# Layer 0's bias moved from four TensorE products to one product and VectorE adds, with the front and the gates' side work reordered

## What was changed

The layer-0 mixing groups lose their bias product: one product spreads the bias into its own PSUM bank, ScalarE copies it to SBUF, and VectorE adds it to each chunk as it takes the chunk from PSUM into a buffer that the conv uses later. ScalarE makes the high parts from that buffer, GpSimd the low parts. The opening products of ones go from 10 to 6, the loads and the merge products are reordered, the sum of layer 2's adapter weight gets its own product, and GpSimd's work around the gates changes order.

```diff
-WARM = 10
+WARM = 6
+        xbuf = conv_pre[:].rearrange("p h q g m -> p (h q g m)")
# loads
-            load("merge1", merge[:, MERGE["Bf1"].start:])
             load("mix_a", mix_a[:])
+            load("merge1", merge[:, MERGE["Bf1"].start:MERGE["A1"].start + 2 * P])
+            load("merge1b", merge[:, MERGE["A1"].start + 2 * P:])
+            load("turn_pack", turn_pack[:])      # identity and adapter, before in mix_a
# GpSimd
+            for s in range(S):
+                pool.wait_ge(x_hi, s + 1)
+                part = slice(s * ROWS, (s + 1) * ROWS)
+                nc.gpsimd.tensor_tensor(act2["lo"][:, part], xbuf[:, part], act2["hi"][:, part].bitcast(F32),
+                                        ALU.subtract).then_inc(x_lo, 1)
+                pool.wait_ge(x_lo, s + 1)
             pool.wait_ge(mix_ready, 1)
             pool.wait_ge(w0_lo, S)
...
             piece_low(W2)
             small_low(LORAS, *small_loras)
-            small_low(A2S, *small_a2)
-            pool.wait_ge(agg2_ready, 1)
-            mixing_matrix(nc.gpsimd, 2).then_inc(mix2_ready, 1)
...
             last.then_inc(w2_summed, 1)
             pool.wait_ge(gated_done, 1)
+            small_low(A2S, *small_a2)
+            pool.wait_ge(agg2_ready, 1)
+            mixing_matrix(nc.gpsimd, 2).then_inc(mix2_ready, 1)
             piece_low(up_piece(0))
# TensorE
             hidden_layer(1, lambda s: h0[:, s, :])
+            merge_rank(0, range(1))
             do_attention()
-            merge_rank(0, range(1))
...
-            merge_rank(0, range(1, 2))
+            merge_rank(0, range(1, 3))
             pe.wait_ge(att_ready, 1)
...
             do_context()
-            merge_rank(0, range(2, S))
+            merge_rank(0, range(3, S))
             merge_rank(1, range(S))
...
             def do_mix0(s):
                 for t in range(T):
-                    product(x_ps(s)[:, tile(t)], xr[:, s, t], mix[0][:, t, :], t == 0, False)
-                pe.wait_ge(rows_ready, 1)
-                product(x_ps(s), pick[0][:], bias_rows[:], False, True).then_inc(mixed0, 1)
+                    last = product(x_ps(s)[:, tile(t)], xr[:, s, t], mix[0][:, t, :], t == 0, t == T - 1)
+                last.then_inc(mixed0, 1)
+            def do_spread0():
+                pe.wait_ge(rows_ready, 1)
+                product(psum[:, PB + 1, :], pick[0][:], bias_rows[:]).then_inc(spread0_done, 1)
...
+                if s == S - 1:
+                    pe.wait_ge(spread0_kept, 1)
                 do_mix0(s)
+                if s == 0:
+                    do_spread0()
...
             do_back(0, 0)
-            do_z0(1, terms0[10:11])
             do_back(0, 1)
-            do_z0(1, terms0[11:])
+            do_z0(1, terms0[10:])
...
             do_spread()
+            do_a2_sum()
             do_conv(0, 1)
             pe.wait_ge(spread_kept, 1)
             do_gated_turn(0)
-            do_sums(PB)
+            do_w2_sums()
+            pe.wait_ge(a2_sum_kept, 1)
# ScalarE
-            w0_high(0); x_high(0); w0_high(1); x_high(1); w0_high(2); x_high(2); x_high(3); w0_high(3)
+            act.wait_ge(spread0_done, 1)
+            nc.scalar.copy(spread2[:], psum[:, PB + 1, :]).then_inc(spread0_kept, 1)
+            for n in range(S):
+                w0_high(n)
+                x_high(n)
# VectorE
-            def x_low(s): ...  # turned_lo = x_ps(s) - turned_hi, after x_hi
+            def x_biased(s):
+                dve.wait_ge(mixed0, s + 1)
+                nc.vector.tensor_tensor(xbuf[:, s * ROWS:(s + 1) * ROWS], x_ps(s), spread2[:], ALU.add)\
+                    .then_inc(x_added, 1)
...
             add_low_rank(0)
+            dve.wait_ge(spread0_kept, 1)
+            x_biased(0)
             add_low_rank(1)
-            x_low(0)
+            x_biased(1)
             weight_low(0)
             add_low_rank(2)
-            x_low(1)
+            x_biased(2)
             weight_low(1)
             add_low_rank(3)
-            for q in range(2, S):
-                x_low(q)
-                weight_low(q)
+            x_biased(3)
+            weight_low(2)
+            weight_low(3)
```

More of the change, by code:

```diff
@@ L74 @@
     ("in_tile", T), ("place", P), ("cw", 2 * C), ("cw_group", 2 * G), ("cw_pick", QP), ("fside", G))
-MIX_A, MIX_A_W = columns(("mask", NB), ("bk0", MK), ("bk2", MK), ("wk0", C * MK), ("ident", P), ("adapter", 1),
-                         ("in_row", T))
+MIX_A, MIX_A_W = columns(("mask", NB), ("bk0", MK), ("bk2", MK), ("wk0", C * MK), ("in_row", T))
+TURN_PACK, TURN_PACK_W = columns(("ident", P), ("adapter", 1))
 MIX_B, MIX_B_W = columns(("wk2", C * MK), ("lower", E1 * E1))
@@ L138, in program @@
         mix_a = sb("mix_a_pack", [P, MIX_A_W])
+        turn_pack = sb("turn_pack", [P, TURN_PACK_W])
         mix_b = sb("mix_b_pack", [P, MIX_B_W])
@@ L180, in program @@
         chosen = sb("adapter_chosen", [R2, B])
-        loaded = {n: sem(f"{n}_loaded") for n in ("first", "second", "mix_a", "mix_b", "merge0", "merge0b", "merge1", "xr0", "xr1",
+        loaded = {n: sem(f"{n}_loaded") for n in ("first", "second", "mix_a", "mix_b", "merge0", "merge0b", "merge1", "merge1b", "turn_pack", "xr0", "xr1",
                                                   "x0", "x1", "later", "lora", "ids")}
@@ L190, in program @@
         att_placed, bias_turned, conv_turned = sem("att_placed"), sem("bias_turned"), sem("conv_turned")
-        spread_done, z0_done, mixed0 = sem("spread_done"), sem("z0_done"), sem("mixed0")
+        spread_done, z0_done, mixed0, spread0_done = sem("spread_done"), sem("z0_done"), sem("mixed0"), sem("spread0_done")
         turned, convolved = sem("turned"), sem("convolved")
-        feat_done, sums_done, gated_turned = sem("feat_done"), sem("sums_done"), sem("gated_turned")
+        feat_done, sums_done, gated_turned, a2_sum_done = sem("feat_done"), sem("sums_done"), sem("gated_turned"), sem("a2_sum_done")
         delta, z_done, mid_mixed = sem("delta"), sem("z_done"), sem("mid_mixed")
         mixed2, up_done, down_done, summed = sem("mixed2"), sem("up_done"), sem("down_done"), sem("out_summed")
-        h_gelu, att_exp, spread_kept = sem("h_gelu"), sem("att_exp"), sem("spread_kept")
+        h_gelu, att_exp, spread_kept, spread0_kept = sem("h_gelu"), sem("att_exp"), sem("spread_kept"), sem("spread0_kept")
         w0_hi, x_hi, win_kept = sem("w0_hi"), sem("x_hi"), sem("win_kept")
-        gate_exp, gatedT_hi, sums_kept = sem("gate_exp"), sem("gatedT_hi"), sem("sums_kept")
+        gate_exp, gatedT_hi, sums_kept, a2_sum_kept = sem("gate_exp"), sem("gatedT_hi"), sem("sums_kept"), sem("a2_sum_kept")
         x2_hi, z_kept, midT_hi = sem("x2_hi"), sem("z_kept"), sem("midT_hi")
@@ L204, in program @@
         piece_hi, small_hi, bf1_scaled = sem("piece_hi"), sem("small_hi"), sem("bf1_scaled")
-        bf0_scaled, x_lo, last_based = sem("bf0_scaled"), sem("x_lo"), sem("last_based")
+        bf0_scaled, x_added, last_based = sem("bf0_scaled"), sem("x_added"), sem("last_based")
         att_kept, att_shifted = sem("att_kept"), sem("att_shifted")
@@ L219, in program @@
         filled, prod2_ready, mix2_ready = sem("filled"), sem("prod2_ready"), sem("mix2_ready")
-        w2_summed, a2_summed = sem("w2_summed"), sem("a2_summed")
+        w2_summed, a2_summed, x_lo = sem("w2_summed"), sem("a2_summed"), sem("x_lo")
         small_split, pool_chain, piece_split = sem("small_split"), sem("gpsimd_chain"), sem("piece_split")
         ONES_FILLED, EDGES_FILLED, GROUPS_FILLED, ROWS_FILLED, MID_FILLED = 1, 3, 4, 9, 10
-        ident = mix_a[:, MIX_A["ident"]]
+        ident = turn_pack[:, TURN_PACK["ident"]]
         rank_in = [merge[:, MERGE[f"A{e}"]] for e in range(ER)]
@@ L272, in gatedT_ps, with sums_ps @@
             return psum[0:E1 * R, (PB + 1, PA)[h], 0:HR]
+        def sums_ps(s):
+            return psum[:, PB, s * SUM_W:(s + 1) * SUM_W]
         def up_ps(f):
@@ L406, in piece_low @@
                 last.then_inc(piece_split, 1)
+            pool.wait_ge(filled, MID_FILLED)
+            for s in range(S):
[4 more added lines that the diff above has]
+                pool.wait_ge(x_lo, s + 1)
             pool.wait_ge(mix_ready, 1)
@@ L413, in _ @@
             small_low(LORAS, *small_loras)
-            small_low(A2S, *small_a2)
-            pool.wait_ge(agg2_ready, 1)
-            mixing_matrix(nc.gpsimd, 2).then_inc(mix2_ready, 1)
             a2 = later[:, LATER["A2"]].rearrange("p (s f) -> p s f", s=S)
+            pool.wait_ge(loaded["later"], 16)
+            pool.wait_ge(small_split, LORAS)
             for q in range(1, S):
@@ L470, in merge_rank @@
                 for q in chunks:
-                    if e == 0 and q == 2:
-                        pe.wait_ge(loaded["merge0b"], 16)
+                    if q == 2:
+                        pe.wait_ge(loaded[f"merge{e}b"], 16)
                     last = product(psum[:, PC + q, :], rank_in[e][:, tile(q)], rank_out[e], e == 0, e == ER - 1)
@@ L492, in _ @@
             do_context()
```

(39 more changed lines are left out.)

## What the kernel has to compute

```python
# layers 0 and 2: attention over 8 kernels, from cond
h = gelu(embedding @ W0 + b0); h = gelu(h @ W1 + b1)
att = softmax(h @ W2 + b2)
out = einsum('boi,bih->boh', einsum('bk,koi->boi', att, weight), x) + (att @ bias_k)[:, :, None]
# layer 0, ffn: out @ W.T + bias + sum_e (out @ A_e.T) @ Bf_e.T * coeffs_e * scales_e
# layers 1 and 3: grouped conv of width 9, + ctx + bias
# layer 1, ffn: top-2 of 4 experts of rank 16, gates = softmax of the router's top logits
# layer 2, ffn: out @ weight.T + bias + the LoRA adapter of the batch row
# layer 3, ffn: gelu(input @ inter_w + inter_b) @ output_w + output_b
x = x + ffn_n(cond_n(x, ...))     # n = 0, 1, 2, 3
```

## Baseline

| what | before |
|---|---|
| median of 3 runs | 172.96 us |
| profiled execution, its own time | 172.49 us |
| span of its slowest core (eight cores 169.5 to 170.7) | 170.7 us |
| TensorE busy (PE) | 162.5 us, 95% of the span |
| VectorE, ScalarE, GpSimd busy | 66.3, 67.4, 58.9 us |
| share of PE in the chain that ended last | 91% |
| layer 0's four mixing groups start on PE at | 16.46, 17.75, 18.86, 19.98 us |
| first product of layer 0's weight starts at | 21.11 us |
| VectorE's 12 operations on rows, weight and x run over | 16.66 to 25.20 us |
| GpSimd's three additions of layer 2's weight run over | 37.57 to 41.54 us |
| the gates' operation of L1048, first and second time (starts 40.38 and 51.75) | 1.21 and 0.19 us |

### Profiler output for the unedited kernel

One profiled execution on the slowest core, in us unless ns is written; L12 is line 12 of the kernel. 1 busy time (PEld: TensorE's weight loads), 2 busy tenths in 40 slices (PEclk: granted clock), 3 DMA queues, 4 the chain that ended last, 5 costly groups with the idle time before them and its releaser, 6 DMA issues.

```text
span 170.7 us, 3091 instructions; the slowest of 8 cores (169.5 to 170.7 us)
## 1 busy us (share of the span) xinstructions
PE 162.5 (95%) x1299; PEld 138.9 (81%) x1299; DVE 66.3 (39%) x143; ACT 67.4 (39%) x123; POOL 58.9 (34%) x60
## 2 busy tenths in 40 slices
PE   7899999998899999999999999999999999999990
PEld 7745999796799999897898888888888888888870
DVE  1366896067886971560533211101110111101360
ACT  3330545733392723172287073451733523320300
POOL 5000009996830000099319156091470820000000
PEclk9999999999999999999999999999999999999998
DMA  5999988100607000005430511505100000000046
GB/s 179 172 316 315 299 317 217 52 6 12 234 4 248 0 4 0 4 2 182 175 142 0 204 42 15 230 0 184 65 0 0 0 0 4 0 0 0 0 123 123
DMA packets 4253, 16.51 MB, mean 97 GB/s; under 512 B 528, under 2 KB 1296, under 8 KB 3088
## 3 DMA queue, kind: packets, MB, share of 16 engines
q1 hardware_dynamic: 3888, 15.93, 29.3%
q10 hardware_dynamic: 352, 0.40, 1.1%
HBM read 15.27 MB, written 1.05 MB: 96 GB/s over the span
## 4 chain that ended last, share of the span: by engine, by line
PE 91%; DVE 3%; ACT 2%; issue 1%; POOL 0%; ACTq 0%; DVEq 0%; POOLq 0%
PE psum L437 88%; PE psum L525 2%; PE psum L549 1%; DVE not_below L1048 1%; ACT turned_hi L811 1%; ACT turned_hi L823 1%; ACT merge_pack L798 1%; ACT h L764 1%; DVE residual L1073 0%; DVE not_below L1046 0%; PE psum L583 0%; DVE rows L1181 0%; DVE gated L1061 0%; POOL ones L381 0%; DVE above L1051 0%
## 5 line engine op out<-in xcount | busy, mean ns | idle before, releaser
L404 POOL TENSOR_TENSOR piece_lo<-piece_raw,piece_hi 128x512 fp32r<-128x512 f32 x36 | 45.8, 1305 | 55.4 <-ACT piece_hi L794 31.5
L1159 DVE TENSOR_TENSOR hidden_lo<-scratch,hidden_hi 128x512 fp32r<-128x512 f32 x16 | 12.4, 774 | 63.0 <-ACT hidden_hi L900 63.0
L895 ACT ACTIVATE scratch<-psum,later_pack 128x512 f32<-128x512 f32 x16 | 11.0, 689 | 43.7 <-PE psum L437 43.6
L437 PE MATMUL psum<-hidden_hi,piece_lo 128*128 128x512 f32 (+1 forms) x66 | 25.3, 383 | 0.0
L437 PE MATMUL psum<-hidden_hi,piece_hi 128*128 128x512 f32 (+1 forms) x66 | 25.3, 383 | 0.0
L437 PE MATMUL psum<-hidden_lo,piece_hi 128*128 128x512 f32 (+1 forms) x66 | 25.2, 383 | 0.0
L437 PE MATMUL psum<-turned_hi,piece_hi 128*128 128x256 f32 (+1 forms) x112 | 23.3, 330 | 0.3 <-ACT turned_hi L823 0.3
L437 PE MATMUL psum<-turned_lo,piece_hi 128*128 128x256 f32 (+1 forms) x112 | 23.5, 332 | 0.0
L437 PE MATMUL psum<-turned_hi,piece_lo 128*128 128x256 f32 (+1 forms) x112 | 23.2, 329 | 0.0
L794 ACT CAST piece_hi<-piece_raw 128x512 fp32r<-128x512 f32 x36 | 19.8, 621 | 2.1 <-DMA piece_raw<-in_pieces 2.1
L437 PEld LDWEIGHTS psum<-turned_lo,piece_hi 128*128 128x128 f32 x112 | 17.7, 189 | 2.7 <-issue 0.8
(11 more groups left out here) (141 smaller groups left out, 205.3 us busy)
## 6 DMA issues: line engine op xcount, KB each, us to landing
piece_raw<-in_pieces SPq DMA_DIRECT2D x9, 1024.0 KB, 4.8
rows<-in_xr SPq DMA_DIRECT2D x2, 512.0 KB, 10.0
piece_raw<-in_w SPq DMA_DIRECT2D x2, 512.0 KB, 10.2
residual<-in_x SPq DMA_DIRECT2D x2, 512.0 KB, 12.6
merge_pack<-in_merge SPq DMA_DIRECT2D x1, 512.0 KB, 7.1
lora_pack<-in_lora SPq DMA_DIRECT2D x1, 512.0 KB, 16.5
out<-rows SPq DMA_DIRECT2D x2, 256.0 KB, 2.8
merge_pack<-in_merge SPq DMA_DIRECT2D x1, 384.0 KB, 3.5
```

The costliest lines, as they stand in the source:

```text
L404: last = nc.gpsimd.tensor_tensor(part["lo"], raw[:, n % RAW_SLOTS, q], part["hi"].bitcast(F32), ALU.subtract)
L437: return nc.tensor.matmul(dst, lhsT, rhs, start=start, stop=stop)
L895: nc.scalar.activation(hidden[:, f % 2], up_ps(f), ACT.Gelu_apprx_tanh, bias=later[:, LATER["interb"]][:, f:f + 1]).then_inc(gelu, 1)
L1159: nc.vector.tensor_tensor(hid["lo"][:, slot], hidden[:, f % 2], hid["hi"][:, slot].bitcast(F32), ALU.subtract).then_inc(hid_lo, 1)
```

## Forecast, written ahead of the run

TensorE was taken to bound the kernel (162.5 us busy of 170.7). Front 1.0 gained, layer 0 0.4 lost and gates 0.7 gained summed to 1.3 us off, 171.6 us, range 170.2 to 173.0.

## On the chip

The edit cost 1.8% of the run time.

| | before | after |
|---|---|---|
| median | 172.71 us (172.42 to 173.17, 4 runs) | 175.79 us (175.5 to 176.3, 4 runs) |
| ratio to before | | 1.0183, 95% interval 1.0156 to 1.021 |
| profiled execution, its own time | 172.49 us | 176.30 us |
| its span, slowest core | 170.7 us | 174.5 us |
| spans of the eight cores | 169.5 to 170.7 us | 169.6 to 174.5 us |

A forecast was written before the change was run, and what follows sets the result against it.

The forecast's parts named there:

- The front: Opening products through attention: six ones products instead of ten and a merge chunk filling a wait; 0.6 to 1.4 us gained.
- slower products: Front: risk that TensorE's products run slower after the longer idle stretch left by fewer opening products; no size given.
- The merge chunk as filler of the 0.59 us wait for the gelu: Front: a merge chunk, two passes of about 0.43 us, fills TensorE's 0.59 us wait for the second gelu.
- Layer 0: Mixing and layer 0: three fewer spreads save 0.66 us, given back in waits for weights' low parts, and 0.4 more lost.
- the strongest way to the other side: Layer 0: GpSimd's low parts of x hold four VectorE weight splits 0.6 to 1.3 us each; TensorE stalls about 2 us, 173.6 us.
- The gates: Around the gates: earlier GpSimd sums and grouped transposes gain 0.5 us, bounded by TensorE's 0.62 us wait; conv copies 0.2.

## Afterwards

### Why the prediction was wrong: the opening products kept TensorE fast, and GpSimd's new work holds VectorE

The forecast was 171.6 us, 1.3 us off; measured were 175.79 us, 3.1 us more than the 172.71 us before.

**The main cause is the cut from ten to six opening products.** Restoring ten, and nothing else, brought the changed kernel from 175.79 to 173.28 us; cutting to six, and nothing else, brought the kernel before from 172.41 to 175.16 us. With six, TensorE ran its fp32 merge passes at about 0.85 us each, its 1.2 GHz level, on six of eight cores until about 11 to 14 us, and at 0.43 us on the others; with ten, all eight ran at the 2.4 GHz level from the first merge product on. Five of the six had not reached that level at all: the twelve opening passes ran 0.21 us apart, at the lower level (the same shape takes 0.11 us in the mixing), and the four passes of ones behind the first layer still took these cores 1.20 us instead of 0.69. The sixth had reached it, waited 1.44 us for the merge weights and fell back (granted clock 0.50 from about 7.3 to 10.7 us). The Trainium skill ("TensorE: Matmul & The Clock Gate", part 1, on the HAM clock gate) tells of these two levels, the lower as the default and after idling; the distances here agree.

**The front (expected 0.6 to 1.4 us gained): this step failed.** It took the four extra products for a delay of the first layer alone. The first layer did start earlier, at 3.72 instead of 5.25 us on core 0 (1.5 us, where 0.6 was allowed: the VectorE operation that was to bound it ran at 4.47, behind the first layer's first product), but mixing began 2.4 us later on the slowest core. The prediction named slower products as a risk, put it down to a longer idle stretch and gave it no price. On core 0 there was no idle stretch, as the first layer's weight loads followed the ones at 3.52 us; what the cut took away was the opening passes themselves. The two merge chunks that TensorE now works through before it takes up the attention's result cost 1.9 us at full speed and 3.7 on the slow core, so it took that result up at 13.43 us although VectorE had it ready at 11.12; the chunk ahead of them cost 2.0 instead of 1.0 us. The slowest of eight cores sets the time, so a gain on two cores (mixing at 14.8 and 15.1 us) bought nothing.

**The merge chunk as filler of the 0.59 us wait for the gelu (a part of that gain): right, once TensorE is fast.** With ten opening products, the kernel with the chunk ahead of the attention took 173.28 us and with it behind 173.96 us, and mixing began 0.6 us earlier in the mean of the cores.

**Layer 0 (expected 0.4 us lost): direction right, size off.** The three spread products fewer did shorten the mixing, by 0.78 us where 0.66 was reckoned. But layer 0's products took 2.2 us longer, where 1.1 was reckoned, a net loss of 1.4 us. Without GpSimd's four subtractions for x's low parts the kernel (with ten opening products) took 171.62 instead of 173.28 us, VectorE's first weight split took 0.68 instead of 1.52 us, and layer 0's products 9.2 instead of 10.4 us; the remaining 1.1 us over before are waits for VectorE's splits, the first of which now starts with layer 0's first product and not 1.4 us ahead of it, because VectorE first waits 0.61 us for the copied spread and the mixing is shorter (no run took these two apart). The hold by GpSimd was the strongest way to the other side that the prediction named, with each of four splits held for 0.6 to 1.3 us and 2 us lost in layer 0. In fact the first split was held for 0.84 us, the second not, the last two for 0.24 together; leaving the subtractions out gained 1.7 us, 1.1 in layer 0 and 0.45 behind the gates. It belonged in the sum. The Trainium skill ("GPSIMD Engine Reference", the table row on SBUF interfaces) says that GpSimd shares them with VectorE and contends with its instructions of two SBUF inputs. The trace agrees: the split, which reads two SBUF tiles, is held, and the bias addition with one input in PSUM stays at 0.68 us beside the same GpSimd work.

**The gates (expected 0.7 us gained): 0.6 came, then 1.0 went.** From the first transpose to the first gates' transposes the slowest core gained 0.57 us, and TensorE's wait of 0.62 us there is gone. GpSimd's hold, from which the prediction took this gain, is not: the gates' operation still took 1.22 us, as 1.21 before, but it comes 0.6 us sooner behind the first transpose. What was missed is the stretch behind: the two operations moved there delay GpSimd's next subtractions onto VectorE's low parts of layer 2's input, 2.70 instead of 1.38 us, and TensorE waits 0.7 us. Moving them back removed that hold, lengthened the one ahead of the gates and brought TensorE's wait there back, and behind this wait two of eight cores fell to the lower clock level (granted clock 0.50 for some 3 us): 173.64 us against 173.28, a difference within the intervals.

**The sum** of the change with ten opening products is +0.9 us (173.28 against 172.41), and the cut adds 2.5 us (2.3 by the ratios to the kernel before, 1.0183 and 1.0051). One thing stays open: with six opening products and the chunks behind the attention the kernel took 177.19 us, 1.4 more than the change; its slow cores regain their speed later, and no run shows what sets that moment.

### What to carry to other kernels

Opening products that compute nothing may be doing work: check the distance between passes behind them, on every core, before cutting them, since the slowest core is what counts. Price half speed for whatever is newly placed on the chain behind a cut, and count a wait of TensorE of about a microsecond as a place where some cores may fall back. Moving a subtraction of two SBUF tiles from VectorE to GpSimd is not free while VectorE does the same kind of operation, so place it where VectorE's operations read PSUM or where VectorE is idle.

### What was unexpected of the hardware

- The granted clock read 1.00 on the cores that were slow from the start, with passes 0.85 to 0.93 us apart as with 0.44. On cores that had been fast and fell back it read 0.50, as on core 1 of the changed kernel. So a 1.00 in the front proved nothing; the distance between starts was the sure sign.
- What falls back is not settled by the length of the wait alone. Ahead of a fall in the front TensorE had waited between 0.59 us (the kernel before with six opening products) and 1.44 us; other cores waited 0.59 or 0.73 us and kept their speed. The kernel before falls back on cores 3 and 5 behind the gates, which costs them 0.7 us.
- The loss is uneven: with six opening products mixing began between 14.8 and 18.9 us on the eight cores of one execution of the changed kernel, and between 15.2 and 20.8 in the kernel before with six; with ten, within 1.0 us of each other. No run shows what makes one core keep its speed and its neighbour lose it.
- A short VectorE operation can be held too: the choice of the adapter (L1041), 48x16 elements with one SBUF tensor and a scalar, took 1.26 us beside GpSimd's subtraction and 0.23 us without it. GpSimd's own subtractions grew from 1.30 to 1.82 us in the same collision.
